# Copies between DRAM tensors cut into 4-KB pieces, deeper rings and earlier index tables in the first convolution

**Trace summary.** The page is one execution under the profiler, slowest core; times in us unless marked ns, Lnnn a source line. Parts: engine busy times, 40 slices in busy tenths (PEclk is TensorE's granted clock), DMA queues, the critical chain, the costliest instruction groups (busy, mean ns, idle before and its releaser), DMA issues. The chain is left out here.

```text
span 5371.9 us, 69318 instructions
## 1 busy us (share of the span) xinstructions
PE 4205.9 (78%) x18116; PEld 2816.8 (52%) x18116; DVE 3032.4 (56%) x10134; ACT 2058.7 (38%) x5016; POOL 2942.1 (55%) x3074
## 2 busy tenths in 40 slices
PE   1377766765999489989999979999789966665777
PEld 1244434443555255644444457777688844434665
DVE  1433336774222489985455533333477879995676
ACT  0022214443111133335555535555222247773444
POOL 0276657775777222212222255555477757776776
PEclk9899989997777699999999989999899977676666
DMA  9277766774222355544444445555699967774555
GB/s 301 52 195 188 190 195 204 208 215 131 55 55 55 123 160 163 164 131 145 145 143 144 141 127 162 160 165 159 200 310 312 308 185 209 211 205 121 158 159 148
DMA packets 1135965, 913.63 MB, mean 170 GB/s; under 512 B 146273, under 2 KB 1004796, under 8 KB 1134873
## 3 DMA queue, kind: packets, MB, share of 16 engines
q1 hardware_dynamic: 1036505, 664.58, 41.6%
q0 software_dynamic: 94288, 206.16, 13.9%
q10 hardware_dynamic: 4784, 38.46, 2.2%
HBM read 585.39 MB, written 361.84 MB: 176 GB/s over the span
## 5 line engine op out<-in xcount | busy, mean ns | idle before, releaser
L1245 POOL DMA_INDIRECT ga_win<-scratch_big,c_idx x392 | 372.1, 949 | 245.8 <-issue 96.4
L631 POOL DMA_INDIRECT sa_win<-scratch_big,c_idx x392 | 371.6, 948 | 165.5 <-issue 113.9
L1245 POOL DMA_INDIRECT gb_win<-scratch_big,c_idx x392 | 378.2, 965 | 125.5 <-issue 118.4
L1245 POOL DMA_INDIRECT gc_win<-scratch_big,c_idx x392 | 371.9, 949 | 124.5 <-issue 115.0
L1245 POOL DMA_INDIRECT po_win<-scratch_big,c_idx x392 | 371.6, 948 | 124.5 <-issue 112.2
L1245 POOL DMA_INDIRECT sb_win<-scratch_big,c_idx x392 | 371.2, 947 | 124.4 <-issue 118.3
L2597 POOL TENSOR_TENSOR ff_small<-ff_small,ff_half_pow 128x4 f32<-128x4 f32 x98 | 98.7, 1007 | 538.8 <-DVE ff_small L2565 538.8
L1422 POOL TENSOR_TENSOR at_sumT<-at_outT,at_xT 128x512 f32<-128x512 f32 x98 | 125.4, 1280 | 453.8 <-ACT at_outT L1492 453.8
L1680 PE MATMUL ga_prow<-c_wg,ga_h1T 128*128 128x256 f32 x1568 | 354.6, 379 | 1.8 <-ACT ga_outb L1721 1.8
L1680 PEld LDWEIGHTS ga_prow<-c_wg,ga_h1T 128*128 128x128 f32 x1568 | 297.8, 190 | 84.3 <-issue 48.8
L1721 ACT ACTIVATE ga_outb<-ga_prow,c_dinv 128x256 f32<-128x256 f32 x392 | 153.5, 475 | 271.8 <-PE ga_prow L1680 271.8
(11 more groups left out here) (562 smaller groups left out, 11388.2 us busy)
## 6 DMA issues: line engine op xcount, KB each, us to landing
scratch_big<-ga_outb SPq DMA_DIRECT2D x98, 512.0 KB, 3.4
gb_rin<-scratch_big SPq DMA_DIRECT2D x98, 512.0 KB, 5.6
at_win<-scratch_msga SPq DMA_DIRECT2D x392, 68.5 KB, 1.9
scratch_big<-in_x ACTq DMA_DIRECT2D x2, 12544.0 KB, 101.6
sa_xT<-in_xT SPq DMA_DIRECT2D x98, 256.0 KB, 3.1
scratch_sT<-sa_hT SPq DMA_DIRECT2D x98, 256.0 KB, 3.4
scratch_big<-sa_hrow SPq DMA_DIRECT2D x98, 256.0 KB, 4.0
sb_hT<-scratch_sT SPq DMA_DIRECT2D x98, 256.0 KB, 3.8
```

The source lines that it names most:

```text
L631: pool.indirect_dma_start(out=win[:, k, b, :], out_offset=None, in_=C.big[0:B2, :], in_offset=bass.IndirectOffsetOnAxis(ap=C.idx[:, 0, at: ...
L1245: pool.indirect_dma_start(out=win[:, k, b, :], out_offset=None, in_=table, in_offset=bass.IndirectOffsetOnAxis(ap=idx[:, at:at + 1], axis= ...
```

**Timings so far.**

| what | value |
|---|---|
| median of three runs | 5381.31 us (5370.79 to 5382.73) |
| the profiled execution | 5373.7 us |
| its span in the trace | 5371.9 us |
| PE busy | 4205.9 us, 78% |
| DVE busy | 3032.4 us, 56% |
| ACT busy | 2058.7 us, 38% |
| POOL busy | 2942.1 us, 55% |
| DMA queue of ScalarE (q10), whole span | 4784 packets, 38.46 MB |

**Task.**

```python
def sage_conv(x, src, dst, W_l, b_l, W_r, n_nodes):
    msg = x[src]
    agg = jax.ops.segment_sum(msg, dst, num_segments=n_nodes)
    cnt = jax.ops.segment_sum(jnp.ones((src.shape[0],), x.dtype), dst, num_segments=n_nodes)
    mean = agg / jnp.maximum(cnt, 1.0)[:, None]
    return mean @ W_l.T + b_l + x @ W_r.T
...
h = jax.nn.relu(sage_conv(x, src, dst, W1_l, b1_l, W1_r, n))
out = sage_conv(h, src, dst, W2_l, b2_l, W2_r, n)
...
x = _layernorm(x + out)   # then attention with a feed-forward part, three GCN layers, a pooling layer
```

**Modification.** It writes the copies as two DMAs whose access pattern has three dimensions: an outer one of 97 (or 98) steps of 4 KB, an inner one of 32 (or 64) steps of 97 (or 98) times 4 KB, and runs of 4 KB. It stores the edge rows before the tables of the overflow blocks instead of after them. In the first convolution it makes three rings six deep, stores the features three tiles behind and the rows four tiles behind the load, and converts the index tables eight tiles ahead instead of six.

```diff
         def _(act):
-            half = NODES // 2
-            act.dma_start(C.big[0:B1, :], A.x[0:B1, :]).then_inc(C.copied, 16)
-            for n in range(2):
-                act.dma_start(C.big[B1 + n * half:B1 + (n + 1) * half, :], A.x[n * half:(n + 1) * half, :]).then_inc(C.copied, 16)
+            def pieces(dram):
+                return dram.rearrange("(a b q) f -> b a (q f)", b=97 if dram.shape[0] == B1 else 98, q=8)
+
+            act.dma_start(pieces(C.big[0:B1, :]), pieces(A.x[0:B1, :])).then_inc(C.copied, 16)
+            act.dma_start(pieces(C.big[B1:B2, :]), pieces(A.x[0:NODES, :])).then_inc(C.copied, 16)
...
             sp.dma_start(C.ptr[:, :], C.ptr_d[:, :].rearrange("(o t) b -> o (t b)", o=1)).then_inc(row_in, 16)
+            sp.wait_ge(rows_ready, 4)
+            sp.dma_start(C.emeta[0:EDGES, :].rearrange("(p j) c -> p (j c)", j=EB), rows[:, :, :].rearrange("p j c -> p (j c)"))\
+                .then_inc(stored, 16)
             sp.wait_ge(meta_ready, 1)
...
                              ov_rows[0:n, h, :, :].rearrange("o p c -> o (p c)")).then_inc(stored, 16)
-            sp.wait_ge(rows_ready, 4)
-            sp.dma_start(C.emeta[0:EDGES, :].rearrange("(p j) c -> p (j c)", j=EB), rows[:, :, :].rearrange("p j c -> p (j c)"))\
-                .then_inc(stored, 16)
...
-    WR, XR, OHR, HR, RR = 4, 4, 3, 3, 3
+    WR, XR, OHR, HR, RR = 4, 6, 3, 6, 6
...
-            for t in range(2, NT + 5):
+            for t in range(2, NT + 4):
...
-                if 4 <= t < NT + 4:
-                    store_features(t - 4)
-                if t >= 5:
-                    store_rows(t - 5)
+                if 3 <= t < NT + 3:
+                    store_features(t - 3)
+                if t >= 4:
+                    store_rows(t - 4)
...
-                    if t == PARTS[n][0] - 6:
+                    if t == PARTS[n][0] - 8:
                         convert(n)
...
-        C.copied, C.n_copies = ctx.enter_context(nc.semaphore("copied")), 3
+        C.copied, C.n_copies = ctx.enter_context(nc.semaphore("copied")), 2
```

**After the run.** Slower: a run takes 7.0% more time than it did.

The changed kernel takes 5751.27 us (median of 4 runs, 5743.63 to 5758.82) against 5380.32 us before: 1.0697 times, interval 1.0683 to 1.0710. It is slower by 371 us.

The account below looks back on a forecast made before the run. It took setup copies, the first gather's wait for them and GpSimd's gathers as bounds: 5381 + 494 - 41 = 5834 us, taken as 5810 because a lone engine may run faster; range 5240 to 5890 us.

Parts of the forecast that it names:

- one DMA engine for the first copy: Setup copies: cut along outer dimension 97, a prime, one engine gets all 12.71 MB; slower by over 0.2%, chance 0.64.
- the rival case: Setup copies: pieces go to all engines, copies end before the gathers, time near 5268 us; faster by over 0.2%, chance 0.34.
- 14.55 MB on the first engine: Setup copies: 12.71 MB plus 1.83 MB of the second copy on one engine, 706 us at 20.6 GB/s.
- 41 us for the index tables: First convolution: deeper rings and earlier conversion remove 41.3 us of GpSimd's waiting for index tables, and no more.
- 24 us for an engine that runs faster alone: Setup copies: an engine alone may run a little faster than beside fifteen others, so 5810 us instead of 5834.
- the 494 us: First convolution's start: the first gather, at 222.6 us before, starts near 716 us, 494 us later.
- weights between small packets: Setup, rival case: weights pass between 4 KB packets, VectorE's wait for the last column shrinks from 101.5 to 30 us.
- GpSimd's gathers set the pace: First convolution: gathers of 371.6 us plus 113.9 us of issue set the pace; only 41.3 us of table waits can go.

**Why the prediction was right, and where it was off.**

**The main cause, predicted and shown: one DMA engine for the first copy.** The prediction held that a copy of 97 by 32 pieces, if it is cut along its outer dimension, leaves one engine with 12.71 MB, since 97 is prime. The trace of the changed kernel shows one engine's share, 6.4% of sixteen, at 26.4 GB/s from 100 to 480 us, and the first gather moved from 222.6 to 591.3 us, 368.7 us of the 371 us lost. With 97 replaced by 194 two engines worked at 52.7 GB/s and the kernel took 5507.0 us; with outer dimensions of 1552 and 784 and the same 4-KB pieces it took 5347.3 us; with contiguous copies and all else of the change kept, 5377.0 us against 5380.5 us before. The Trainium skill ("DMA: Bandwidth & Descriptors", in the section on why a DMA increments its semaphore by 16) states that a DMA runs on the largest number of engines up to 16 that divides the slowest dimension of both its sides. For 97 and 194 the traces agree: one engine and two. The prediction gave this case a chance of 0.64; its range, 5240 to 5890 us, was wide enough for the rival case too.

**The size: errors that partly cancel.** The forecast of 5810 us is 59 us over the measured 5751 us, nearer than its terms were. It put 14.55 MB on the first engine (the first copy and a fourteenth of the second) at 20.6 GB/s, 706 us, and the first gather 494 us later than before; it took off 41 us for the index tables and 24 us for an engine that runs faster alone. The mis-sized term is the 494 us: the gather came 369 us later. An engine alone moved 26.4 GB/s, where 20.6 GB/s was its rate beside fifteen others; at 26.4 GB/s the 14.55 MB are an estimated 551 us. The copies ended at 579 us, since the second copy's issue was held on ScalarE's queue until the first was nearly through and that copy then took another 98 us. Against these 125 us too many stand the 24 us allowed, and the 41 us that did not come: from its first gather to that of the second, the first convolution took 564.0 us where it had taken 560.1 us. That so little was left is in part luck.

**A path that the prediction did not see: the barrier.** It had the gathers wait for the copies with the stages before them unharmed. In the trace setup itself ends late: VectorE had its last column at 59 us, but the held issue kept ScalarE's queue until 479 us, and the edge tables, begun at 149 us before, began at 480.5 us. This did not set the end: when the tables were done the copies were not, SyncE's queue waited another 22.3 us for them, and the first gather came 12.6 us after they had ended. That the issue was held by the first engine's full queue is an inference; that it goes with the engine count was measured: 477 us with one engine, 237 us with two, 26 us with sixteen.

**Right, but worth less than said: weights between small packets.** In its rival case, with the pieces on all engines, the prediction let VectorE's wait of 101.5 us for the weights shrink to an estimated 30 us and the kernel reach 5268 us. With the pieces on all engines the wait was 43.8 us and the kernel took 5347 us: the first gather came 41.9 us earlier than before, since the edge-table stage then ran under the copies and waited 15.7 us for its own loads (3.5 us before), and the 41 us of the convolution did not come.

**Wrong: the 41.3 us of the index tables.** The prediction had GpSimd's gathers set the pace of the first convolution, and read GpSimd's wait for index tables as time that deeper rings and earlier tables would take off. The wait went and 50.9 us of waits for TensorE's sums took its place; with contiguous copies the rings, distances and tables together gave a ratio of 0.9999 (0.9989 to 1.0009). What sets the stage is SyncE's queue: 5.4 us or more a tile, for seven DMA issues and, by the program, four address loads, against 4.98 us of GpSimd's gathers, and it waited only 4 us in 400. With contiguous copies and the feature stores moved to ScalarE's queue, the round fell to 4.4 us and the kernel by 43 us, to 5334.0 us. A wait that ends last is worth its time only if what feeds it is not itself the pace.

**What to carry to other kernels.**

Before a copy is reordered to get smaller pieces, look at the size of its outer dimension, for the order decides how many engines share it: here 97 left one, 194 two, and 1552 with 784 all sixteen. A copy that nobody reads yet can still hold a stage, if its issue is held and a barrier waits for that queue: here the edge tables began 331 us later. When a ring's wait is to be removed, count what the issuing queue does per tile first; if its round is longer than the gathers', as here 5.5 us against 4.98 us, deeper rings only move the wait.

**What was unexpected in the hardware.**

The issue of one DMA lasted 477.4 us behind a DMA on the same queue that had 3,104 pieces for one engine, and 236.6 us where those pieces were on two; contiguous copies were issued in about 0.6 us each. One engine alone copied between DRAM tensors at 26.4 GB/s, two at 52.7 GB/s, and sixteen at 20.6 to 21.4 GB/s each. The packet's size hardly mattered for the copies, 4 KB or 51.8 KB, but it did for the small loads that shared the engines: with all of the change but the copies the same, VectorE's wait behind them was 98.7 us with contiguous copies and 43.8 us with pieces of 4 KB on all engines.
